# The opening of a two-layer vision tower: three tokens a partition, an identity made by VectorE, and the first keys and queries moved on two queues

## What was changed

Loads: x comes first, for each chunk as rows of three consecutive tokens a partition, and the transposed patches are put back in token order by the copy out of PSUM. The position table, Wq and Wk follow; Wv, Wo and bo are issued by ScalarE after its first copies. The second image has a buffer of its own. The identity is made by VectorE instead of GpSimd. Tokens, norm and transposes go by groups of three tiles. The setup's jobs are put in another order. The first pair's parts have staging of their own, its queries are moved by SyncE, its keys by ScalarE in four DMAs of 1,026 columns.

```diff
-    jobs = [(-1, 0, "k", 0, c) for c in range(NC)] + [(-1, 0, "q", 0, 0)] + [(-1, 0, "m", 0, c) for c in range(4)]
+    jobs = [(-1, 0, "m", 0, c) for c in range(2)] + [(-1, 0, "q", 0, 0)] + [(-1, 0, "k", 0, c) for c in range(NC)]
+    jobs += [(-1, 0, "m", 0, c) for c in range(2, 4)]
...
+FIRST_BANKS = (6, 7, 6, 7, 0, 1, 6, 7)
+FIRST_PAIRS = 1 + NC
...
+        pt_at = nc.lookup_mloc(pt_whole).addr
+        first_high = nc.alloc_sbuf_tensor_at("first_high", [128, FIRST_PAIRS, CH], FR, offset=pt_at)
+        first_rest = nc.alloc_sbuf_tensor_at("first_rest", [128, FIRST_PAIRS, CH], FR, offset=pt_at + 4 * FIRST_PAIRS * CH)
...
+        xin_peer = wexp[:, 0, :, :].rearrange("p t c -> p (t c)")[:, 0:NT * F].rearrange("p (t f) -> p t f", f=F)
...
-            sp.dma_start(base[:], pe.rearrange("(t p) d -> p t d", p=T)).then_inc(cls_loaded, 16)
             sp.dma_start(w_tok[:], W).then_inc(tok_w_loaded, 16)
             xs = x.rearrange("b h w f -> b (h w) f")
 
-            def load_image(b):
-
-                xb = xs[b, :, :]
-                sp.dma_start(xin[1:T, 0, :], xb[0:T - 1, :]).then_inc(x_loaded, 16)
-                sp.dma_start(xin[:, 1:NT - 1, :], xb[T - 1:T * (NT - 1) - 1, :]
-                             .rearrange("(t p) f -> p t f", p=T)).then_inc(x_loaded, 16)
-                sp.dma_start(xin[0:LAST, NT - 1, :], xb[T * (NT - 1) - 1:SEQ - 1, :]).then_inc(x_loaded, 16)
+            def load_image(b, dst):
+
+                rows = xs[b, :, :]
+                for c in range(NC):
+                    def part(p, end, j, j_end):
+
+                        first = CH * c + 3 * p + j - 1
+                        count = (end - p) * (j_end - j)
+                        sp.dma_start(dst[p:end, 3 * c + j:3 * c + j_end, :].rearrange("p j f -> p (j f)"),
+                                     rows[first:first + count, :].rearrange("(p j) f -> p (j f)", j=j_end - j)
+                                     ).then_inc(x_loaded[b][c], 16)
+
+                    part(int(c == 0), T - int(c == NC - 1), 0, 3)
+                    if c == 0:
+                        part(0, 1, 1, 3)
+                    if c == NC - 1:
+                        part(T - 1, T, 0, 2)
 
             sp.wait_ge(xin_zero, 1)
-            load_image(0)
-            sp.wait_ge(cls_loaded, 16)
+            load_image(0, xin)
+            sp.dma_start(base[1:T, 0, :], pe[1:T, :]).then_inc(cls_loaded, 16)
             sp.dma_start(base[0:1, 0, :], cls_tok[0, :, :]).then_inc(cls_loaded, 16)
-
-            def load(dst, src):
-
-                NLOAD[0] += 16
-                sp.dma_start(dst, src).then_inc(loaded, 16)
-
-            load(w_k0[:], Wk)
-            load(w_q0[:], Wq)
-
-            sp.wait_ge(xT_ps, 1)
-            load_image(1)
+            sp.dma_start(base[:, 1:NT, :], pe[T:SP, :].rearrange("(t p) d -> p t d", p=T)).then_inc(cls_loaded, 16)
+            sp.dma_start(w_q0[:], Wq).then_inc(qk_loaded, 16)
+            sp.dma_start(w_k0[:], Wk).then_inc(qk_loaded, 16)
+            load_image(1, xin_peer)
...
+            sp.wait_ge(rest_done, 1)
+            for j, rows in enumerate((low, high)):
+                for half in (low, high):
+                    for dst, src in ((q_high, first_high), (q_rest, first_rest)):
+                        sp.dma_start(dst[half, j, :].bitcast(FP32),
+                                     src[rows, 0, :].bitcast(FP32)).then_inc(first_q_moved, 16)
             for i, (_, _, kind, pair, c) in enumerate(JOBS):
+                if i < FIRST_JOBS:
+                    continue
...
-            nc.gpsimd.memset(ident[:], 0.0)
...
-            def normed_T(k, dst, first):
-
-                act.wait_ge(xnT_ps[k], 1)
-                copy(dst[:].rearrange("p (c w) -> p c w", c=NC), banks(first, 3, D, CH)).then_inc(xnT_ready[k], 1)
+            def first_normed_T():
+
+                for c in range(NC):
+                    act.wait_ge(xnT_ps[0], c + 1)
+                    copy(xnT[:, CH * c:CH * (c + 1)], ps[:, c * BANK:c * BANK + CH]).then_inc(xnT_ready[0], 1)
...
+                dst, first = ((xinT, 0), (xinT_peer, 3))[n]
+                for c in range(NC):
+                    act.wait_ge(xT_ps, NC * n + c + 1)
+                    copy(dst[:, CH * c:CH * (c + 1)].rearrange("f (p j) -> f j p", j=3),
+                         ps[0:F, (first + c) * BANK:(first + c) * BANK + CH].rearrange("f (j p) -> f j p", j=3)
+                         ).then_inc(xT_ready, 1)
...
+                first_jobs = jobs_at(-1, 0)
+                for i in first_jobs[:2]:
+                    high_part(i)
+                first_normed_T()
+                for i in first_jobs[2:-2]:
+                    high_part(i)
+                act.wait_ge(rest_done, FIRST_PAIRS)
+                for j, rows in enumerate((slice(0, K0), slice(K0, 2 * K0))):
+                    for to, src in ((slice(0, K0), first_high), (slice(K0, 2 * K0), first_rest)):
+                        act.dma_start(k_all[to, j, :].bitcast(FP32),
+                                      src[rows, 1:1 + NC, :].rearrange("p c w -> p (c w)").bitcast(FP32)
+                                      ).then_inc(first_k_moved, 16)
+                for i in first_jobs[-2:]:
...
-            load(w_vo[:], Wv.rearrange("m (h d) -> m h d", h=H0))
-            load(bo_t[:], bass.AP(bo.tensor, 0, [[0, T], [1, D]]))
-            load(w_o0[:], Wo.rearrange("(h d) n -> d h n", h=H0))
-
+            patches(0)
+            act.dma_start(w_vo[:], Wv.rearrange("m (h d) -> m h d", h=H0)).then_inc(vo_loaded, 16)
+            act.dma_start(w_o0[:], Wo.rearrange("(h d) n -> d h n", h=H0)).then_inc(vo_loaded, 16)
+            act.dma_start(bo_t[:], bass.AP(bo.tensor, 0, [[0, T], [1, D]])).then_inc(bo_loaded, 16)
             patches(1)
-            patches(2)
-            normed_T(0, xnT, 3)
             stream()
...
+            def identity():
+
+                steps, turned, equal = xnT[:, 0:32], xnT[:, 32:64], xnT[:, 64:96]
+                nc.vector.memset(ident[:], 0.0)
+                link(nc.vector.memset(steps[:, 0:1], 0.0))
+                for w in (1, 2, 4, 8, 16):
+                    link(nc.vector.tensor_scalar(steps[:, w:2 * w], steps[:, 0:w], float(w), None, ALU.add))
+                link(nc.vector.transpose(turned, steps))
+                link(nc.vector.tensor_tensor(equal, steps, turned, ALU.is_equal))
+                for n in range(4):
+                    rows = slice(32 * n, 32 * n + 32)
+                    last = nc.vector.tensor_copy(ident[rows, rows], equal[rows, :])
+                last.then_inc(ident_ready, 1)
...
+                dve.wait_ge(bo_loaded, 16)
+                dve.wait_ge(xn_ready[0], NC)
+                nc.vector.tensor_tensor(y[:], xn[:], over_tiles(bo_t), ALU.add)
+                for c in range(NC):
+                    first_tokens(h_new, 1, c)
+                dve.wait_ge(tok_read, 2 * NC)
+                mark_rows()
...
+            def first_tokens(dst, n, c):
+
+                dve.wait_ge(tok_ready, NC * n + c + 1)
+                tiles = (slice(None), slice(3 * c, 3 * c + 3), slice(None))
+                nc.vector.tensor_tensor(dst[tiles].rearrange("p t d -> p (t d)"),
+                                        ps[0:T, (3 + c) * BANK:(3 + c) * BANK + 3 * D],
+                                        base[tiles].rearrange("p t d -> p (t d)"), ALU.add).then_inc(tok_read, 1)
+
+            def first_norm():
+
+                for c in range(NC):
+                    first_tokens(h, 0, c)
+                    dve.wait_ge(tok_read, c + 1)
+                    for t in range(3 * c, 3 * c + 3):
+                        last = nc.vector.bn_stats(stats[:, t, :], h[:, t, :])
+                    link(last)
+                    last = rstd_step(0, LN_EPS, 3 * c, 3 * c + 3)
+                link(last)
+                for step in range(1, RSTD_STEPS):
+                    link(rstd_step(step, LN_EPS))
+                for c in range(NC):
+                    normalise(xn, h, 3 * c, 3 * c + 3).then_inc(xn_ready[0], 1)
+
+            identity()
+            dve.wait_ge(cls_loaded, 48)
+            first_norm()
             stream()
...
+            def patches_T(n):
+
+                src, first = ((xin, 0), (xin_peer, 3))[n]
+                for c in range(NC):
+                    pe_.wait_ge(x_loaded[n][c], 16 if c == 1 else 32)
+                    if n == 1:
+                        pe_.wait_ge(tok_read, c + 1)
+                    for j in range(3):
+                        at = (first + c) * BANK + T * j
+                        last = nc.tensor.transpose(ps[0:F, at:at + T], src[:, 3 * c + j, :], ident[0:T, 0:T])
+                    last.then_inc(xT_ps, 1)
 
             def patches(n):
 
-                pe_.wait_ge(x_loaded, 48)
-                pe_.sem_clear(x_loaded)
-                tokens_T(xin, F).then_inc(xT_ps, 1)
-                pe_.wait_ge(xT_ready, n)
+                src = (xinT, xinT_peer)[n]
```

(150 more changed lines are left out.)

## The program it belongs to

```python
h = x.reshape(b, 1024, 29) @ W + pe            # tokens, 128 wide
h = concatenate([cls_tok, h], axis=1)          # 1025 tokens
n = layernorm(h)                               # eps 1e-5
q, k = n @ Wq, n @ Wk                          # 8 heads of 64
v = n @ Wv                                     # 8 heads of 128
scores = q @ k.T / 8;  scores = where(scores == 0, -1e9, scores)
o = softmax(scores) @ v;  o = o @ Wo + bo + n  # then a second norm (eps 1e-6), gamma, beta
h = h + o
h = h + product_key_ffn(layernorm(h))          # top 16 of 64 x 64 keys a head
h = h + attention_1(layernorm(h))              # mixes by a row chosen from the batch
h = h + routed_gqa(layernorm(h))
```

## The kernel as it stood

| what | before |
|---|---|
| time, median of 3 runs | 1099.82 us (1098.42 to 1100.45) |
| the profiled execution: its own time, its span | 1101.11 us, 1099.2 us |
| spans of the 8 cores | 1093.7 to 1099.2 us |
| busy over the span: PE, DVE, ACT, POOL | 83%, 75%, 62%, 18% |
| mean granted TensorE clock, slowest core | 0.921 |
| DMA | 31.21 MB, mean 28 GB/s |

### Profiler output for the unedited kernel

How to read it: one execution, slowest core, us unless ns; L and a number is a source line. 1 busy time by engine, 2 the same in 40 slices (tenths; PEclk the granted TensorE clock), 3 DMA queues, 4 the chain that set the end, 5 groups by cost and what they waited for, 6 DMA issues and landing times. The chain is left out here.

```text
span 1099.2 us, 16831 instructions; the slowest of 8 cores (1093.7 to 1099.2 us)
## 1 busy us (share of the span) xinstructions
PE 908.9 (83%) x5130; PEld 671.5 (61%) x5130; DVE 827.5 (75%) x3404; ACT 683.7 (62%) x1114; POOL 201.2 (18%) x296
## 2 busy tenths in 40 slices
PE   2689999999988999899879997883668447899896
PEld 2468877877767767676667775651436324555554
DVE  1356556677997979987999899958996569777761
ACT  0278878899878878788869875842223122454453
POOL 0000000003213232323413331331564000000000
PEclk9889999999999999999999998996778668899997
DMA  4332111111122121111111111000000100000000
GB/s 115 80 90 65 39 27 28 31 46 26 40 65 65 37 54 27 26 27 26 27 27 27 27 26 26 1 1 1 1 1 5 22 4 1 1 1 1 1 8 13
DMA packets 40696, 31.21 MB, mean 28 GB/s; under 512 B 16579, under 2 KB 40222, under 8 KB 40606
## 3 DMA queue, kind: packets, MB, share of 16 engines
q1 hardware_dynamic: 39302, 29.02, 11.8%
q10 hardware_dynamic: 1304, 1.11, 0.4%
HBM read 4.36 MB, written 0.52 MB: 4 GB/s over the span
## 5 line engine op out<-in xcount | busy, mean ns | idle before, releaser
L1719 PE MATMUL ps<-pt_whole,v_all 128*128 128x342 f32 x768 | 250.4, 459 | 0.0
L835 ACT ACTIVATE rings<-ps 114x1026 f32<-114x1026 f32 (+1 forms) x146 | 150.0, 1027 | 60.3 <-PE ps L1719 36.3
L1374 DVE CUSTOM_DVE_ANT_0 rings<-rings 114x1025 f32<-114x1025 f32 x144 | 183.0, 1271 | 5.0
L975 ACT ACTIVATE rings<-rings,rowmax 114x1025 f32<-114x1025 f32 x144 | 166.4, 1156 | 24.6 <-DVE rowmax L1374 24.5
L1719 PEld LDWEIGHTS ps<-pt_whole,v_all 128*128 128x128 f32 x768 | 143.8, 195 | 57.2 <-issue 4.2
L835 ACT ACTIVATE pt_whole<-ps 128x912 f32<-128x912 f32 x144 | 134.2, 932 | 39.9 <-PE ps L1999 39.9
L1999 PEld LDWEIGHTS ps<-ident,rings 114*128 114x128 f32 x1152 | 124.7, 140 | 39.3 <-ACT rings L975 3.3
L1999 PE MATMUL ps<-ident,rings 114*128 114x114 f32 x1152 | 136.1, 261 | 2.4 <-ACT pt_whole L835 2.3
L1082 ACT ACTIVATE big<-ps 114x684 f32<-114x684 f32 (+1 forms) x108 | 75.0, 739 | 89.7 <-PE ps L1719 89.5
L1371 DVE TENSOR_SCALAR rings<-rings 114x1025 f32<-114x1025 f32 x144 | 101.4, 704 | 37.0 <-ACT rings L835 23.1
L1719 PE MATMUL ps<-k_all,q_high 128*114 128x342 f32 x432 | 114.0, 373 | 7.1 <-DMA q_rest<-pair_rest 6.7
(11 more groups left out here) (284 smaller groups left out, 1521.2 us busy)
## 6 DMA issues: line engine op xcount, KB each, us to landing
q_high<-pair_high SPq DMA_DIRECT2D x96, 85.5 KB, 2.1
q_rest<-pair_rest SPq DMA_DIRECT2D x96, 85.5 KB, 2.2
k_all<-pair_high SPq DMA_DIRECT2D x48, 85.5 KB, 2.1
k_all<-pair_rest SPq DMA_DIRECT2D x48, 85.5 KB, 2.2
base<-in_position_table SPq DMA_DIRECT2D x1, 513.0 KB
w_vo<-in_L_attn_Wv ACTq DMA_DIRECT2D x1, 512.0 KB
w_o<-in_L_attn_Wo ACTq DMA_DIRECT2D x1, 512.0 KB
routes<-in_L_ffn_W_q SPq DMA_DIRECT2D x2, 256.0 KB
```

The costliest lines, as they stand in the source:

```text
L835: return nc.scalar.activation(dst, src, ACT.Copy)
L975: nc.scalar.activation(mrow(u), mrow(u), ACT.Exp, bias=rowmax[:, u % UNITS:u % UNITS + 1], scale=-1.0, accum_out=rowsum[:, u % UNITS:u % U ...
L1374: nc.vector.tensor_tensor_reduce(out=mrow(s), in0=ring[:, s % 2, 0:SEQ], in1=mrow(s), scale=-1.0 / math.sqrt(K0), scalar=3.0e38, op0=ALU.a ...
L1719: return nc.tensor.matmul(out_, lhsT, rhs, start=start, stop=stop)
```

## Forecast, written ahead of the run

TensorE's 144 successive score blocks were taken to bound the end through the first score's start. Gains of 10.5, 4 and 5 us put it at 34 us, 19.5 earlier: 1099.8 - 19.5 gives 1080 us, range 1074 to 1089.

## Timing with the edit

Run time went down by 0.59%.

| what | before | changed |
|---|---|---|
| time, median | 1099.91 us (1098.42 to 1101.51, 5 runs) | 1093.8 us (1091.82 to 1095.24 in 4 of 5 runs) |
| ratio of the times, 95% interval | | 0.9941 [0.9923, 0.9959] |
| spans of the 8 cores, median | 1097.45 us | 1088.7 us |
| first addition of the position table, median core | 24.7 us | 18.0 us |
| first projection of keys or queries, median core | 36.5 us | 29.7 us |

The change makes the kernel 0.6% faster, about 6.5 us, a third of the 19.8 us that was forecast. The fifth run of the changed kernel, with its cores at a lower granted clock, took 1145.45 us; the ratios here leave out runs like it. The share of before in the last row is the mean of three windows of 1 us of core 4 (0.95, 0.99, 0.38; 258, 242, 83 GB/s).

What follows compares the result with a forecast made beforehand.

Steps and rivals of the forecast that it cites:

- An earlier first score reaches the end almost whole: All 144 score blocks on TensorE: the first score matmul's time, 53.54 us before, sets the end; 19.5 us earlier expected.
- The patches come at 7 us instead of 17.5: Start of the kernel: x loaded first, in five issues with three tokens a row; patches at 7 us, gain 10.5.
- From the first transpose to the first projection 15 us, by groups of tiles: First transpose to first key matmul: work overlaps by groups of three tiles; 15 us instead of 19.1, gain 4.
- First projection to first score 12 us instead of 16.9, since keys and queries are moved on two queues: Key matmuls to first score: 8 moves on SyncE, 4 wide on ScalarE, about 130 GB/s a queue; gain 5 us.
- Half clock after the wait for the moves: The half clock seen from 55 to 57.5 us, after an idle wait, was expected to come again.
- The way to no change: transfers limited by bytes: Before the first score: 5.2 MB at 100 GB/s again take 52 us, time 1099; chance 0.03 of within 0.2%.
- TensorE waits in program order for the second image: Counterargument before the first projection: TensorE waits for value weights and second image; value weights at 25 us cost 4 us.

## Review

### Why the prediction missed

The forecast was 1080 us with a range from 1074 to 1089; measured were 1093.8. The direction was right, and the gain a third of what was forecast. The forecast added up to a first score at 34 us; it came at 45.6 (53.3 before, median core). Of the 11.6 us between, 9.0 lie from the first transpose to the first projection and 3.9 from there to the first score; the patches came 1.3 us earlier than forecast.

The main cause of the small gain: the new loads are cut into rows so that most of the image, and the first tile of the position table, go as transfers of 113 rows. In the stretch in which they run, 5 to 8 us, the trace shows a mean busy share of the 16 DMA engines of 0.07 and 20 GB/s moved. The table, now queued behind them, landed at 18.0 us, and the second image at 25.7; layer norm and the first projection stood behind these two. With the same loads issued as 112 rows and one row, and nothing else changed, the table came at 12.4 us, the last transposes of the second image at 17.5, the first projection at 22.7 instead of 29.7, and the kernel took 7.4 us less (ratio to the kernel before 0.9874 against 0.9941). That is over half of the missing 13.8. Which of the 113-row transfers costs most, those of the image or that of the table, wasn't separated.

Point by point:

- *An earlier first score reaches the end almost whole.* Right in the main. Over ten kernels the first score lay between 35.7 and 53.3 us (median core), and the span behind it between 1042.2 and 1045.8. Small steps can get lost in that spread: with the query moves put first on top of the split into 112 rows and one, the first score came 2.7 us earlier and the time didn't move clearly (0.9868 against 0.9874).
- *The patches come at 7 us instead of 17.5.* Right: the transposes began at 5.75 us, the token matmuls at 8.6.
- *From the first transpose to the first projection 15 us, by groups of tiles.* This is the step that failed: it took 24.0 us. It counted the engines' work and left out what VectorE needs from DRAM for it, the position table, which the change put behind x. I had looked at a stretch of the kernel before in which 139 GB/s moved (5 to 10 us, the value weights and the position table on their way) and took it for the rate of the queue; in the changed kernel the same stretch moved 38. The grouping itself gave nothing on VectorE: from the first addition to the start of the normalisation 6.9 us passed, 6.25 before. And the 113 rows aren't all of this miss: with 112 rows and one the stretch still took 18.9 us.
- *First projection to first score 12 us instead of 16.9, since keys and queries are moved on two queues.* Failed too: 15.9 us on the median core. The keys went out on their own queue, but SyncE issued the query moves behind 1.2 MB of weights for later stages: the first of them at 34.1 to 39.9 us on the eight cores, though the queries were done soon after 31. With the query moves put ahead of those weights this stretch took 12.8 us, the first score came at 42.4 instead of 45.6, and the kernel took 4.7 us less. Both halves together (112 rows and one, queries first) brought the first score to 35.7 us, where 34 had been forecast; what remains of the time, 1086 against 1080, goes with three cores whose table landed 5 us later than on the fastest ones and whose spans are the longest (1082.8 to 1084.7, the others 1077.0 to 1080.4).
- *Half clock after the wait for the moves.* As said: TensorE did nothing from 40 to 45 us, and its granted clock was 0.50 (1.2 GHz) from 45 to 50.
- *The way to no change: transfers limited by bytes.* The danger was seen in the right place and in the main for the wrong reason. Up to 8 us the share of 0.07 excludes bytes. With the second image's 0.1 MB loaded ahead of the table (query moves first, value weights behind the table, and without this load the table at 15.7 us), the table landed 4.8 us later, at a DMA share of 0.08 to 0.19 up to 15 us; the five issues of that image held SyncE for 4.5 of them. Holding 1 MB of value weights back gave 2.2 us on the table and nothing at the projection. Bytes do count where the DMA is full: from 10 to 15 us (0.94, 214 GB/s on core 4), and from 35 to 40 us (1.02, 214 GB/s), with the key moves and the late weights on their way. There the two queues share one rate; I had counted some 130 GB/s for each.
- *TensorE waits in program order for the second image.* Right as a wait: its last transpose ran at 25.7 us and the fusing job and the projection came behind. Turned behind the first projections, in a kernel with the query moves first and the value weights behind the table, it let the projection start 2.7 us earlier, but the first score gained nothing: TensorE then idled for 5.0 us (slowest core) and did the rest at half clock.

The Trainium skill has a rule for the transfers of 113 rows, on the page "DMA: Bandwidth & Descriptors", in the section "Why a DMA increments its semaphore by 16 and not by 1": a copy is spread over the largest number of engines, up to 16, that divides the slowest dimension of both sides. By that rule, 113 rows go through one engine, 112 through 16. The trace agrees: the share was 0.07 from 5 to 8 us, which is near 1/16, and 0.27 from 8 to 10; with the split it was 0.30 and 0.61 in the same stretches (core 4). That the 113-row transfers are the ones running is inferred from the order of issue and from this experiment; no row names a single DMA engine.

Open: why the table lands at 11 us on some cores and at 16 on others once the split is made. In both kernels with the split it landed earlier on each of the even cores (10.9 to 12.6 us) than on any odd one (13.4 to 16.4), and on core 7 the DMA was full while it was awaited (share 1.04 to 1.18 from 10 to 16 us). It wasn't tried to load the table in pieces of 112 rows, or to let the value weights wait in that version.

### What to carry to other kernels

When loads are put into another order, list for every engine on the chain what it needs from DRAM, and look at the DMA share beside the GB/s in windows of 1 to 3 us: a low share (here 0.07) in a stretch in which somebody waits for a transfer can mean a transfer on few engines, which holds up what is queued behind it. Cut loads so that the row count has 16 as a factor (tried here as 112 and 1 in place of 113). And put a move on the critical path ahead of the loads for later stages in the issuing engine's program: here that brought the first score from 45.6 to 42.4 us.

### What the runs showed of the hardware

- Where transfers of 113 rows ran (changed kernel, core 4, 5 to 8 us), the DMA moved 19 to 21 GB/s at a share of 0.07; with the second image in front of the table it stayed at 19 to 46 GB/s up to 15 us.
- Such transfers also hold the issuing engine: the five issues of the second image took 10.05 us on SyncE in the changed kernel's slowest core; as 112 rows and one, seven issues took 3.05 us on the same core.
- Moves on two queues share one rate: with key and query moves on their way together (query moves first, 35 to 40 us, slowest core) 223 GB/s at a share of 0.96; in the kernel before, one queue issuing 85.5 KB moves one by one made 136 at 0.60 (45 to 50 us).
- With the second image turned behind the first projections, TensorE's granted clock went from 1.00 to 0.50 after a stretch of 5 us in which it worked for 0.85 (slowest core), and that image's token matmuls took 4.15 us instead of 2.22.
